# A fused convolution, attention and routing layer on eight cores: the first half of the input in two quarters, a fourth filter buffer, late exponentials, a moved sum

## The chip, the cores and the metric

The kernel runs on the eight cores of one Trainium2 chip. Each core computes its own 1024 of the 8192 rows of the output; the cores exchange nothing, and every core reads all weights. The metric is the device time of the slowest core, in microseconds (us). PE is TensorE, DVE is VectorE, ACT is ScalarE, POOL is GpSimd and SP is SyncE, which issues most of the DMAs. Each engine works through its own instructions in order and waits on semaphores; SP does the same with its DMA issues.

## The reference

The input `x` has 8192 rows (two sequences of 4096) of 4096 values. In short:

```
xn  = layernorm(x)
q,k,v = split(conv1d(xn, conv_w[3, 4096, 3072], 'SAME') + conv_b)      # 1024 columns each
qh,kh,vh = q@wq+bq, k@wk+bk, v@wv+bv                                   # 16 heads of 64
p   = softmax(causal(qh*scale @ kh^T)) in blocks of 128 rows;  o = (p@vh)@wo+bo
s   = o @ proj_w + proj_b                                              # back to 4096 columns
w   = top-8 of 64 softmax(xn @ router_w^T);  f = xn*sum(w) + w@expert_bias
out = x + s * silu(f)
```

## The kernel before, in words

**Rows and variants.** The 1024 rows of a core are split into 512 even and 512 odd ones, each in four tiles of 128 rows: tiles 0 to 3 hold the even rows, 4 to 7 the odd ones. The convolution of width 3 works on pairs of rows: from an even tile E and an odd tile O, transposed so that channels lie on the partitions, the kernel forms four bf16 variants of the input by adding and subtracting neighbours (two products on DVE for variants 1 and 2, one on POOL for variant 0, and variant 3 on POOL or DVE). With four matching filter variants, four matmuls per 128 channels replace the six that three taps on two rows would take.

**Input stage.** SP loads the eight tiles in halves of 1 MB (`HALF` gives the order 0, 4, 1, 5, then 2, 6, 3, 7). DVE takes the layernorm statistics (`ln_stats`, line 259, eight instructions of 512 columns a tile), ACT the square root (`ln_root`), DVE the coefficients (`ln_coef`, lines 277 and 278), ACT applies them in four quarters of 1024 columns (`ln_apply`). Then come 32 items, 16 for each half of the rows: an item transposes two blocks of 128 channels of two even and two odd tiles on PE (`tr`, line 222) into two of three PSUM banks, ACT copies them to SBUF, POOL adds the edge columns (lines 494 and 496) and the variants are written. One step later PE computes the router's logits of the item, and in the second half two steps later the matmuls of the first convolution chunk (`conv0`). The statistics of the second half's tiles are put between the items of the first, three an item, until `n_stat` is 32; items before that write variant 3 on POOL, the later ones on DVE. At step 16 POOL issues four small constant loads; at steps 13 and 15 the first two filter units are prepared.

**Convolution.** 24 chunks `p` of 128 output columns, each of eight units `g` of 512 channels; a unit is 16 matmuls of 128x512 (`conv_unit`). The right-hand side of a matmul is two runs of 256 columns, one for each half of the rows. `prep(n + LOOK)`, called before unit n, issues the 768 KB filter load on SP and turns the three taps into four bf16 variants, one instruction on ACT and three on DVE. The float32 filters lie in `NF` = 3 buffers used in turn, so SP can issue a load when the conversion three units back is done. After unit 7 of a chunk `evac(p)` combines the four PSUM banks: one instruction on ACT, then four products on DVE.

**Around it.** In chunks 8 and 16, eight units project the queries and the keys into `kh` (16 KB a partition); the queries are stored to DRAM from there (2 MB, on POOL's queue, `k_qsp`). In chunks 4 to 7 and 9 to 15 POOL copies weights, converted to bf16, through `cbuf`, four buffers in the space of `kh`. From chunk 16 on the attention scores of 16 blocks are computed in slots between the units; `at_exp` has four exponentials for each of two PSUM banks on ACT, `at_nrm` normalises on DVE, and `side_rest` puts them after the unit's matmuls and, at the last unit of a chunk, ahead of `evac`. At the end, 32 pieces of 1024 columns multiply `s` by the gate on DVE and add `x` on POOL (line 225 in both, `finish`); only the last piece adds on DVE, in two halves.

The order on each engine is the order of the calls in the program; there is no planner.

Of the kernel before, what the change touches and what calls it, by code (L numbers as in the profile page):

```python
# [79 lines left out]
def build_program():  # L80
# [6 lines left out]
    d_xe = din("xe", [32, 512])  # L87
# [8 lines left out]
    d_cst = din("cst", [128, 217])  # L96
# [13 lines left out]
    with contextlib.ExitStack() as es:  # L110
# [28 lines left out]
        t_edge = sb("tEdge", [128, 128], F32)  # L139
# [18 lines left out]
        fq = [f32v(B_F + 6144 * i, 1024) for i in range(NF)]  # L158
# [77 lines left out]
        VP = (3, 1, 2, 0)  # L236
        SLOT = (0, 2, 1, 3, 4, 6, 5, 7)
        HALF = ((0, 4, 1, 5), (2, 6, 3, 7))

        def xt(j):  # L240
            return xn[:, SLOT[j], :]

        k_x = [None] * 8
        for hf in range(2):
# [3 lines left out]
            if hf == 0:  # L248
                k_rw = SY.dma(S("sRW"), rwT.rearrange("p c e -> p (c e)"), d_rw)
# [42 lines left out]
        r32 = slice(0, 32)  # L292
        p_xe = bank(1)[r32, :]
        xs = {}

        def xe_mean():
            k = DV.do(lambda e: e.bn_stats(stats[r32, 384:390], xe), k_xe, tok=True)
            k = DV.do(lambda e: e.bn_aggr(t_mv[r32, 16:18], stats[r32, 384:390]), k, tok=True)
            xs["k"] = mm(p_xe[:, 0:2], t_blk, t_mv[r32, 16:18], True, True, k, k_c1, tok=True)

        def xe_var():
            k = tt(DV, t_xd[:, 0:1], t_mv[r32, 16:17], p_xe[:, 0:1], ALU.subtract, xs["k"])
            k = DV.do(lambda e: e.scalar_tensor_tensor(t_xd[:, 1:2], t_xd[:, 0:1], t_xd[:, 0:1],
                                                       t_mv[r32, 17:18], ALU.mult, ALU.add), k, tok=True)
            k = mm(p_xe[:, 4:6], t_blk, t_xd[:], True, True, k, tok=True)
            xs["k"] = act(t_sd[r32, 8:9], p_xe[:, 5:6], AF.Sqrt, k, k_tab, bias=t_eps[r32, :], scale=4.0)

        def xe_norm():
            k = DV.do(lambda e: e.reciprocal(t_rh[r32, 8:9], t_sd[r32, 8:9]), xs["k"], tok=True)
            k = DV.do(lambda e: e.tensor_scalar(t_nmh[r32, 8:9], p_xe[:, 0:1], t_rh[r32, 8:9], -1.0,  # L310
                                                ALU.mult, ALU.mult), k, tok=True)
            k = act(xe, xe, AF.Identity, k, bias=t_nmh[r32, 8:9], scale=t_rh[r32, 8:9])
            for z in range(4):
                xs["k"] = tr(PS[:, 32 * z:32 * z + 32], xe[:, 128 * z:128 * z + 128],
                             t_i128f[0:32, 0:32], k, tok=(z == 3))
# [13 lines left out]
        for i, j in enumerate(HALF[0]):  # L329
            ln_stats(j, xt(j), all_r, k_x[j], 0, 2)  # L330
            if i:
                coef(HALF[0][i - 1])
                apply(HALF[0][i - 1], range(4 if i < 3 else 2))
            c = 2
            if i == 0:
                xe_var()
                ln_stats(j, xt(j), all_r, k_x[j], 2, 4)
                xe_norm()
                c = 4
            k_sd = ln_var(j, all_r, ln_stats(j, xt(j), all_r, k_x[j], c, 8))  # L340
# [11 lines left out]
        ui = []  # L352
        nu = 0
# [10 lines left out]
        for kind, _, _ in stream:  # L364
            ui.append(nu % NU)
            nu += kind != "w"
        f_free = [[k_ed] for _ in range(NF)]
# [4 lines left out]
        def prep(n):  # L372
# [3 lines left out]
            f, u = n % NF, ui[n]  # L376
# [38 lines left out]
        def h2(a):  # L415
            return a.rearrange("p (h f) -> p h f", h=2)
# [4 lines left out]
        def conv0(n, cc):  # L421
# [5 lines left out]
            for v in (1, 2, 0, 3):  # L427
                k_m[v] = mm(h2(bank(v)), usl[u][:, v, cc, :], vreg[:, 2 * VP[v]:2 * VP[v] + 2, c, :],
# [4 lines left out]
        def conv_unit(n):  # L433
# [3 lines left out]
            for v in (1, 2, 0, 3):  # L437
                if g == 0:
                    PE.wait(b_free[v])
                for cc in range(4):  # L440
                    k_m[v] = mm(h2(bank(v)), usl[u][:, v, cc, :],
                                vreg[:, 2 * VP[v]:2 * VP[v] + 2, 4 * g + cc, :],
# [13 lines left out]
        late_act = {}  # L456
        late_dve = {}
        for i in range(12):
            late_act.setdefault(13 + i, []).append((HALF[1][i % 4], i // 4 + 1))

        items = [(hf, i) for hf in range(2) for i in range(16)]
        PE.wait(k_edge)
        for st_ in range(len(items) + 2):
            if st_ < len(items):
                hf, i = items[st_]
                e = st_ % 3
                cs = (2 * i, 2 * i + 1)
                bE, bO = bank(5 + rn % 3), bank(5 + (rn + 1) % 3)
                PE.wait(*ring[rn % 3])
                for cc in range(2):  # L470
                    for t in range(2):
                        j = 2 * hf + t
                        k_te = tr(bE[:, 256 * cc + 128 * t:256 * cc + 128 * t + 128],
                                  xt(j)[:, 128 * cs[cc]:128 * cs[cc] + 128], t_i128f[:],
                                  k_xn[j][cs[cc] // 8], tok=(cc == 1 and t == 1))
                PE.wait(*ring[(rn + 1) % 3])
                for cc in range(2):
                    for t in range(2):
                        j = 4 + 2 * hf + t
                        k_to = tr(bO[:, 256 * cc + 128 * t:256 * cc + 128 * t + 128],  # L480
                                  xt(j)[:, 128 * cs[cc]:128 * cs[cc] + 128], t_i128f[:],
                                  k_xn[j][cs[cc] // 8], tok=(cc == 1 and t == 1))

                def cc2(z):
                    return z.rearrange("p (c f) -> p c f", c=2)

                def vout(v):
                    return vreg[:, 2 * VP[v] + hf, cs[0]:cs[0] + 2, :]

                E0, E1 = esb[e][:, :, 0:256], esb[e][:, :, 1:257]  # L490
                O0, O1 = osb[e][:, :, 0:256], osb[e][:, :, 1:257]
                k_ec = act(E0, cc2(bE), AF.Copy, k_te, *eo_free[e])
                k_oc = act(O1, cc2(bO), AF.Copy, k_to)
                GP.do(lambda g, e=e, a=cs[0], s=2 * hf + 1: g.tensor_copy(
                    esb[e][:, :, 256:257], edge[:, a:a + 2, s:s + 1]), k_edge, *eo_free[e])
                k_p = GP.do(lambda g, e=e, a=cs[0], s=2 * hf: g.tensor_copy(
                    osb[e][:, :, 0:1], edge[:, a:a + 2, s:s + 1]), tok=True)
                if n_stat < 32:
                    tt(GP, vout(3), E0, E1, ALU.subtract, k_ec, k_p, tok=False)
                    ring[rn % 3] = [k_ec]  # L500
                else:
                    ring[rn % 3] = [tt(DV, vout(3), cc2(bE), E1, ALU.subtract, k_ec, k_p)]
                k_v0 = tt(GP, vout(0), O0, O1, ALU.subtract, k_ec, k_oc, k_p)
                tt(DV, vout(1), E0, cc2(bO), ALU.add, k_ec, k_oc, tok=False)
                k_v2 = tt(DV, vout(2), cc2(bO), E0, ALU.subtract)
# [5 lines left out]
                if st_ < 5:  # L511
                    apply(HALF[0][late_apply[st_][0]], [late_apply[st_][1]])
                for j, what in late_act.get(st_, ()):
                    if what == "root":
                        k_sd = ln_root(j, all_r, agg[j])
                        sq[j] = k_sd
                    else:
                        apply(j, [what])
                for _ in range(3):
                    if n_stat < 32:  # L520
# [582 lines left out]
```

How the kernel before makes its waits and increments, by code:

```python
    def wait(self, *toks):  # L50
        for t in toks:
            if t is None:
                continue
            s, v = t
            if self.got.get(s.h.name, 0) >= v:
                continue
            self.got[s.h.name] = v
            self.ops.append(lambda e, s=s, v=v: e.wait_ge(s.h, v))
# [1 line left out]
    def do(self, f, *toks, tok=False):  # L60
        self.wait(*toks)
        if not tok:
            self.ops.append(f)
            return None
        self.sem.n += 1
        self.ops.append(lambda e: f(e).then_inc(self.sem.h, 1))
        return (self.sem, self.sem.n)
# [1 line left out]
    def dma(self, sem, out, in_, *toks):  # L69
        self.wait(*toks)
        sem.n += 16
        self.ops.append(lambda e: e.dma_start(out=out, in_=in_).then_inc(sem.h, 16))
        return (sem, sem.n)
```

## Time and profile before

| | |
|---|---|
| three runs, us | 1083.48, 1271.87, 1111.2 (median 1111.2) |
| profiled execution, us | 1080.68 |
| its span on the slowest core; all cores | 1079.0; 1073.5 to 1079.0 |
| mean granted PE clock of the cores | 0.996 to 0.998 of full speed |
| PE busy | 1007.7 us (93%) |
| DVE busy | 723.7 us (67%) |
| ACT busy | 428.0 us (40%) |
| POOL busy | 240.7 us (22%) |
| DMA moved | 263.62 MB, 244 GB/s over the span |
| chain that ended last | PE 71%, DVE 11%, DMA 10% |

The profiled execution's own time is 1.7 us above its span. The times of three runs spread widely; the rows below are all from the one profiled execution, on its slowest core. Busy time of PE is modelled from the starts of pipelined matmuls, so a busy PE need not be at its peak, and some matmul records are missing.

### The profile page before, as it was taken

To read this page: it belongs to the slowest core of one execution; us is meant where nothing else is said; L and a number is where in the kernel's file an instruction comes from. 1 tells how busy PE (TensorE), PEld (TensorE's weight loads), DVE (VectorE), ACT (ScalarE), POOL (GpSimd) and SP (SyncE) were. 2 spreads that over 40 slices of the span, in tenths; PEclk is the share of its full clock that TensorE was granted. 3 is DMA by queue.
4 is the path that set the end of the run, shared out by engine and by line. 5 is a ranking of instruction groups with operands and counts; after the bars stand their busy time and mean duration, and the time that the engine had idled before them with its cause. 6 is when DMAs were issued, how large, how long until landed. Compare 5 with 4: busy or idle time off the path is not lost.

```text
span 1079.0 us, 16318 instructions; the slowest of 8 cores (1073.5 to 1079.0 us)
## 1 busy us (share of the span) xinstructions
PE 1007.7 (93%) x5172; PEld 463.8 (43%) x5172; DVE 723.7 (67%) x1066; ACT 428.0 (40%) x685; POOL 240.7 (22%) x299
## 2 busy tenths in 40 slices
PE   0568999999999999999999999999999999899997
PEld 0345544444444444444444444444444444433332
DVE  6798778767766247667676457776878654455555
ACT  4658534333322333333333255565655322044322
POOL 0465310001212001111111100011110100467774
PEclk9999999999999999999999999999999999999999
DMA  9943348779999687888888666767787798889873
GB/s 278 334 145 96 118 116 251 226 220 289 293 291 301 188 267 255 265 286 293 291 297 284 204 229 210 235 208 260 241 269 238 244 300 241 273 287 298 252 260 137
DMA packets 61560, 263.62 MB, mean 244 GB/s; under 512 B 7410, under 2 KB 7682, under 8 KB 59170
## 3 DMA queue, kind: packets, MB, share of 16 engines
q1 hardware_dynamic: 48756, 218.22, 62.7%
q0 software_dynamic: 12576, 44.24, 13.2%
q8 instruction: 43, 0.70, 0.3%
q14 instruction: 41, 0.34, 0.1%
q10 hardware_dynamic: 144, 0.11, 0.0%
HBM read 233.35 MB, written 29.38 MB: 243 GB/s over the span
## 4 chain that ended last, share of the span: by engine, by line
PE 71%; DVE 11%; DMA 10%; issue 4%; ACT 2%; SPq 1%; DVEq 0%; POOL 0%; ACTq 0%
PE PS L218 69%; DVE AL L225 9%; DMA AL<-cw 8%; DMA AL<-x 2%; PE PS L222 2%; DVE AL L259 2%; ACT AL L229 1%; ACT PS L231 1%; SPq L72 0%; DVEq L58 0%; DVE tNm L745 0%; DVE AL L1020 0%; DVE tMv L266 0%; DVE AL L918 0%; DVE tNmh L278 0%
## 5 line engine op out<-in xcount | busy, mean ns | idle before, releaser
L218 PE MATMUL PS<-AL 128*128 128x512 bf16 (+2 forms) x4608 | 944.7, 372 | 12.5 <-DVE AL L225 10.2
L218 PEld LDWEIGHTS PS<-AL 128*128 128x128 bf16 (+2 forms) x4608 | 416.9, 100 | 524.7 <-issue 57.3
L225 DVE TENSOR_TENSOR AL<-AL 128x512 bf16<-128x512 f32 (+1 forms) x582 | 405.3, 724 | 162.1 <-DMA AL<-cw 77.4
L229 ACT ACTIVATE AL<-AL 128x1024 bf16<-128x1024 f32 (+1 forms) x205 | 215.7, 1054 | 350.9 <-PE PS L218 234.3
L225 POOL TENSOR_TENSOR AL<-AL 128x512 bf16<-128x512 f32 (+1 forms) x74 | 117.0, 1587 | 94.6 <-ACT AL L229 61.0
L225 DVE TENSOR_TENSOR AL<-PS,AL 128x512 bf16<-128x512 f32 (+2 forms) x134 | 108.1, 808 | 27.9 <-ACT AL L229 15.1
L229 ACT ACTIVATE AL<-PS 128x512 f32<-128x512 f32 (+2 forms) x88 | 55.9, 669 | 59.2 <-PE PS L222 31.6
L1020 DVE SCALAR_TENSOR_TENSOR AL<-AL,tSc,PS 128x1024 f32<-128x1024 f32 x32 | 41.0, 1280 | 54.3 <-PE PS L218 54.3
L222 PE MATMUL PS<-tCst,AL 128*128 128x128 f32 (+2 forms) x272 | 40.5, 291 | 39.3 <-ACT AL L229 15.5
L229 ACT ACTIVATE AL<-AL,tScb 128x1024 f32<-128x1024 f32 x32 | 36.8, 1151 | 82.6 <-DVE AL L1020 82.6
L229 ACT ACTIVATE AL<-PS,tCst 128x512 bf16<-128x512 f32 (+1 forms) x56 | 36.5, 681 | 59.3 <-PE PS L218 59.3
L225 DVE TENSOR_TENSOR AL<-AL,PS 128x512 f32<-128x512 f32 (+1 forms) x80 | 54.1, 676 | 3.2 <-ACT AL L229 3.2
L222 PEld LDWEIGHTS PS<-tCst,AL 128*128 128x128 f32 (+2 forms) x272 | 32.6, 149 | 52.0 <-issue 48.6
L231 ACT ACTIVATE PS<-PS,tNm 128x128 f32<-128x128 f32 x128 | 43.4, 341 | 26.5 <-DVE tNm L745 26.5
L72 POOL DMA_DIRECT2D AL<-pw x16 | 8.5, 531 | 179.0 <-PE PS L218 179.0
L72 POOL DMA_DIRECT2D AL<-qhs x16 | 12.1, 754 | 153.0 <-PE PS L218 124.1
L259 DVE BATCH_NORM_STATS2 AL<-AL 128x6 f32<-128x512 f32 x64 | 40.1, 676 | 7.4 <-DMA AL<-x 7.3
L229 ACT ACTIVATE AL<-AL,tNmh,tRh 128x1024 f32<-128x1024 f32 (+1 forms) x33 | 39.7, 1224 | 12.5 <-DVE tNmh L278 11.6
L72 POOL DMA_DIRECT2D AL<-wo x8 | 4.3, 535 | 157.4 <-PE PS L218 157.4
L396 DVE CAST AL<-AL 128x1024 bf16<-128x1024 f32 x16 | 11.1, 693 | 36.4 <-PE PS L218 36.4
L694 POOL CAST AL<-AL 128x1024 bf16<-128x1024 f32 x24 | 26.3, 1096 | 6.6 <-DMA AL<-pw 6.6
L231 ACT ACTIVATION_READ_ACCUMULATOR PS<-PS,tNm 128x1 f32 x128 | 26.5, 207 | 0.0
(65 smaller groups left out, 249.6 us busy)
## 6 DMA issues: line engine op xcount, KB each, us to landing
AL<-cw SPq DMA_DIRECT2D x192, 768.0 KB, 6.3
AL<-x SPq DMA_DIRECT2D x16, 1024.0 KB, 27.7
AL<-x POOLq DMA_DIRECT2D x32, 512.0 KB, 7.2
out<-AL SPq DMA_DIRECT2D x31, 512.0 KB, 5.0
AL<-pw POOLq DMA_DIRECT2D x16, 512.0 KB, 8.1
AL<-pw SPq DMA_DIRECT2D x16, 512.0 KB, 6.2
wbs<-AL POOLq DMA_DIRECT2D x24, 256.0 KB, 7.1
AL<-wbs SPq DMA_DIRECT2D x24, 256.0 KB, 11.5
```

The lines of the kernel that those rows point to most:

```text
L72: self.ops.append(lambda e: e.dma_start(out=out, in_=in_).then_inc(sem.h, 16))
L218: return PE.do(lambda e: e.matmul(out, lhsT, rhs, start=start, stop=stop, skip_group_check=skip), *toks, tok=tok)
L222: return PE.do(lambda e: e.transpose(out, in_, ident), *toks, tok=tok)
L225: return eng.do(lambda e: e.tensor_tensor(out, a, b, op), *toks, tok=tok)
L229: return AC.do(lambda e: e.activation(out, in_, func, bias=bias, scale=scale), *toks, tok=tok)
L231: return AC.do(lambda e: e.activation(out, in_, func, bias=bias, scale=scale, accum_out=accum), *toks, tok=tok)
L259: k = DV.do(lambda e, c=c: e.bn_stats(stats[rows, s0 + 6 * c:s0 + 6 * c + 6], src[rows, 512 * c:512 * c + 512]), loads[c * len(loads) // 8 ...
L396: k1 = DV.do(lambda e: e.tensor_copy(uq[u], fq[f]), k, u_free[u], tok=True)
L694: k_cast[i % 4] = GP.do(lambda e: e.tensor_copy(cst[i % 2], cbuf[i % 4]), k_cld[i], k_copy[i % 2], tok=True)
L1020: z_tok[m] = DV.do(lambda e, i=i, t=t, sb0=sb0: e.scalar_tensor_tensor(gw[i], xg[i], t_sc[:, t:t + 1], bank2(sb0 + 2), ALU.mult, ALU.add), ...
```

## The change

The input is now worked off in three parts. Part 0 is tiles 0 and 4 alone, part 1 tiles 1 and 5, eight items each with four blocks of 128 channels of one even and one odd tile; part 2 is tiles 2, 3, 6 and 7 in 16 items as before. Only tiles 0 and 4 have their statistics ahead of the items. The other 48 statistics stand between the items by the list `STEPS`, the square roots one step after a tile's last statistic, the normalisations by the list `applies`. All 16 items of parts 0 and 1 write variant 3 on POOL. The variants are laid out so that the convolution's right-hand side is four runs of 128 columns (`h4`, `vset`). The edge rows become 48 instead of 32, the router's weights are loaded in two halves, behind tiles 4 and 1, the four constant loads move from step 16 to step 20, and both first filter units are prepared at step 15.

Filter buffer 3 lies in the upper half of the space of `kh`. It takes part in chunks 4 to 7 and 9 to 15 (`wide`); SP waits for the router's end, or for the store of the queries, before a load into it. `cbuf` has two buffers left, and the keys' or queries' first write waits for the fourth buffer's last reader.

At the last unit of a chunk the exponentials of the second bank and the normalisation come after `evac`. The sum of the piece before the last goes from POOL to DVE.

```diff
+                if j in (4, 1):
+                    h = len(k_rw)
+                    k_rw.append(SY.dma(S(f"sRW{h}"), rwT[:, 16 * h:16 * h + 16, :].rearrange("p c e -> p (c e)"),
+                                       d_rw[:, 1024 * h:1024 * h + 1024]))
...
-        for i, j in enumerate(HALF[0]):
-            ln_stats(j, xt(j), all_r, k_x[j], 0, 2)
...
+        j = HALF[0][0]
+        ln_stats(j, xt(j), all_r, k_x[j], 0, 2)
+        xe_var()
+        ln_stats(j, xt(j), all_r, k_x[j], 2, 4)
+        xe_norm()
+        k_sd = ln_var(j, all_r, ln_stats(j, xt(j), all_r, k_x[j], 4, 8))
+        j = HALF[0][1]
+        ln_stats(j, xt(j), all_r, k_x[j], 0, 2)
+        coef(HALF[0][0])
+        apply(HALF[0][0], range(4))
...
+        k_sd = ln_var(j, all_r, ln_stats(j, xt(j), all_r, k_x[j], 2, 8))
+        coef(j)
+        apply(j, [0])
...
+            wide = kind == "conv" and (4 <= p < 8 or 9 <= p < 16)
+            if wide and len(rot) == NF:
+                rot.insert(0, NF)
+            elif not wide and len(rot) > NF:
+                rot.remove(NF)
+            rot.append(rot.pop(0))
+            fi.append(rot[-1])
...
-            f, u = n % NF, ui[n]
+            f, u = fi[n], ui[n]
+            if f == NF:
+                SY.wait(rd["wm"] if p < 8 else k_qsp)
...
-                            vreg[:, 2 * VP[v]:2 * VP[v] + 2, 4 * g + cc, :],
+                    k_m[v] = mm(h4(bank(v)), usl[u][:, v, cc, :], vset(v, slice(0, 4), 4 * g + cc),
...
+        ORDER = HALF[0][2:] + HALF[1]
+        STEPS = (2, 2, 2, 2, 4, 4, 0, 0, 4, 4, 4, 5, 5, 5, 5, 0)
+        applies = {0: [(4, 1)], 2: [(4, 2)], 4: [(4, 3)], 5: [(1, 0)], 6: [(1, 1)], 7: [(5, 0)],
+                   8: [(5, 1)], 9: [(1, 2)], 10: [(5, 2)], 11: [(1, 3)], 12: [(5, 3), (2, 0)],
+                   13: [(6, 0)], 15: [(3, 0), (7, 0)]}
+        parts = [(0, i) for i in range(8)] + [(1, i) for i in range(8)] + [(2, i) for i in range(16)]
...
-                if n_stat < 32:
+                if pt < 2:
                     tt(GP, vout(3), E0, E1, ALU.subtract, k_ec, k_p, tok=False)
...
-                if st_ == 16:
+                if st_ == 20:
...
-                if st_ in (13, 15):
-                    prep((st_ - 13) // 2)
+                if st_ == 15:
+                    prep(0)
+                    prep(1)
...
-        cbuf = [f32v(B_KH + 4096 * i, 1024) for i in range(4)]
+        cbuf = [f32v(B_KH + 4096 * i, 1024) for i in range(2)]
...
+        def side_end(slot):
+            for n in range(NHB):
+                if s_at[n] + 1 == slot:
+                    at_exp(n, 1)
+                    at_nrm(n)
...
+                    side_rest(slot, g == UNITS - 1)
                 if g == UNITS - 1:
                     evac(p)
+                    if slot is not None:
+                        side_end(slot)
...
-                o_tok[m] = tt(GP, gw[i], gw[i], xg[i], ALU.add, m_tok[m], x_tok[m])
+                o_tok[m] = tt(GP if m < NM - 2 else DV, gw[i], gw[i], xg[i], ALU.add, m_tok[m], x_tok[m])
```

## Rows read from the trace of the kernel before

**Rows 1.** Waits of PE, whole span: engine, line, releaser, total us, times, longest.
```profile
PE PS L222 <- ACT AL L229: 15.5, 3, 8.2
PE PS L222 <- DVE AL L225: 15.4, 14, 1.9
```

**Rows 2.** Busy time by stretch; after the engines: granted clock, DMA share, GB/s.
```profile
9.60:39.66 30.06, 4.05 (x19) 3.28 (x20) 22.79 (x49) 16.37 (x21) 1.35 (x3) 1.00 1.00 334
39.66:89.51 49.85, 37.00 (x257) 22.94 (x255) 47.70 (x87) 33.57 (x51) 31.37 (x59) 0.97 0.56 189
94.54:149.62 55.08, 55.08 (x350) 30.58 (x350) 42.41 (x70) 30.45 (x43) 17.84 (x40) 1.00 0.22 75
...
406.99:600.87 193.88, 193.70 (x896) 87.47 (x896) 136.75 (x197) 62.18 (x62) 29.68 (x41) 1.00 0.84 279
```

**Rows 3.** DVE in order of time: start, us, instruction, idle before and releaser.
```profile
19.51 2.47 DVE L259 BATCH_NORM_STATS2 AL<-AL 128x6 f32<-128x512 f32 x4 [0.98 <-DMA AL<-x]
...
32.58 2.47 DVE L259 BATCH_NORM_STATS2 AL<-AL 128x6 f32<-128x512 f32 x4 [1.10 <-DMA AL<-x]
...
39.66 0.69 DVE L225 TENSOR_TENSOR AL<-AL,PS 128x512 bf16<-128x512 f32 x1 [3.15 <-ACT AL L229]
...
93.14 0.69 DVE L225 TENSOR_TENSOR AL<-PS,AL 128x512 bf16<-128x512 f32 x1 [1.75 <-POOL AL L496]
```

**Rows 4.** Groups of DVE instructions, 39.66 to 89.51: busy, mean ns, idle before.
```profile
L225 DVE TENSOR_TENSOR AL<-PS,AL 128x512 bf16<-128x512 f32 x21 | 14.2, 681 | 0.7 <-ACT AL L229 0.7
```

**Rows 5.** POOL in order of time, 15 to 110 us.
```profile
54.49 2.04 POOL L225 TENSOR_TENSOR AL<-AL 128x512 bf16<-128x512 f32 x2 [2.56 <-ACT AL L229]
...
90.44 0.69 POOL L72 DMA_DIRECT2D tI<-i  x1
```

**Rows 6.** ACT in order of time, 25 to 100 us.
```profile
36.60 1.24 ACT L229 ACTIVATE AL<-AL,tNmh,tRh 128x1024 f32<-128x1024 f32 x1 [0.68 <-DVE tNmh L278]
...
81.65 1.04 ACT L229 ACTIVATE AL<-AL 128x1024 bf16<-128x1024 f32 x1
```

**Rows 7.** DVE in order of time, query projection: first and sixth weight conversion.
```profile
354.83 0.69 DVE L396 CAST AL<-AL 128x1024 bf16<-128x1024 f32 x1 [2.76 <-PE PS L218]
...
372.10 0.69 DVE L396 CAST AL<-AL 128x1024 bf16<-128x1024 f32 x1 [2.76 <-PE PS L218]
```

**Rows 8.** PE in order of time, 150 us on.
```profile
405.05 1.02 PE L218 MATMUL PS<-AL 128*128 128x512 bf16 x4 [1.98 <-ACT AL L229]
406.99 83.04 PE L218 MATMUL PS<-AL 128*128 128x512 bf16 x384 [0.92 <-DVE AL L225]
...
649.39 0.61 PE L222 MATMUL PS<-tI,AL 128*128 128x128 bf16 x8
649.84 0.59 PE L218 MATMUL PS<-tMask,tI 128*128 128x512 bf16 x2
...
659.84 2.75 PE L218 MATMUL PS<-AL 128*128 128x512 bf16 x12 [1.20 <-DVE AL L225]
```

**Rows 9.** Waits of PE, 230 to 601 us.
```profile
PE PS L218 <- DVE AL L225: 2.2, 4, 0.9
```

**Rows 10.** POOL in order of time, 340 to 425 us: after the store of the queries.
```profile
395.96 1.52 POOL L72 DMA_DIRECT2D AL<-qhs  x2 [11.17 <-DMA qhs<-AL]
```

**Rows 11.** DVE in order of time, 376 to 412 us: conversion of unit (8,5).
```profile
385.91 2.09 DVE L225 TENSOR_TENSOR AL<-AL 128x512 bf16<-128x512 f32 x3 [1.36 <-PE PS L218]
```

**Rows 12.** The chain that ended last, end of chunk 16: start, us, what.
```profile
655.39 1.49 ACT PS L231 x8
```

**Rows 13.** Waits of PE, 601 to 830 us.
```profile
PE PS L218 <- DVE AL L225: 2.8, 4, 1.2
```

**Rows 14.** All engines in order of time, 1050 us to the end.
```profile
1071.31 2.34 POOL L225 TENSOR_TENSOR AL<-AL 128x1024 f32<-128x1024 f32 x1 [1.75 <-DVE AL L225]
...
1072.18 2.02 DVE L225 TENSOR_TENSOR AL<-AL 128x512 f32<-128x512 f32 x1
...
1074.90 0.69 DVE L225 TENSOR_TENSOR AL<-AL 128x512 f32<-128x512 f32 x1
```

More of the change, by code:

```diff
@@ L363, in build_program @@
                 slot += 1
-        for kind, _, _ in stream:
+        for kind, p, _ in stream:
+            wide = kind == "conv" and (4 <= p < 8 or 9 <= p < 16)
[5 more added lines that the diff above has]
+            fi.append(rot[-1])
             ui.append(nu % NU)
             nu += kind != "w"
-        f_free = [[k_ed] for _ in range(NF)]
+        f_free = [[k_ed] for _ in range(NF + 1)]
         u_free = [None] * NU
@@ L462, in build_program @@
+        parts = [(0, i) for i in range(8)] + [(1, i) for i in range(8)] + [(2, i) for i in range(16)]
         PE.wait(k_edge)
-        for st_ in range(len(items) + 2):
-            if st_ < len(items):
-                hf, i = items[st_]
+        for st_ in range(len(parts) + 2):
+            if st_ < len(parts):
+                pt, i = parts[st_]
                 e = st_ % 3
-                cs = (2 * i, 2 * i + 1)
+                nc_ = 4 if pt < 2 else 2
+                w = 512 // nc_
+                qs = (pt,) if pt < 2 else (2, 3)
+                cs = range(nc_ * i, nc_ * i + nc_)
@@ L490, in build_program @@
[L490 to L497, printed above, removed]
@@ L498, in build_program @@
-                if n_stat < 32:
+                for b_, o, slot_ in ((bE, 0, rn), (bO, 4, rn + 1)):
+                    PE.wait(*ring[slot_ % 3])
+                    for z, (c, q) in enumerate([(c, q) for c in cs for q in qs]):
+                        k = tr(b_[:, 128 * z:128 * z + 128], xt(o + q)[:, 128 * c:128 * c + 128],
+                               t_i128f[:], k_xn[o + q][c // 8], tok=(z == 3))
+                    if o == 0:
+                        k_te = k
+                k_to = k
@@ new lines, in cw, with cq @@
+                def cw(z):
+                    return z.rearrange("p (c f) -> p c f", c=nc_)
+                def cq(z):
+                    return z.rearrange("p c (q f) -> p c q f", f=128) if pt == 2 else z
+                def vout(v):
+                    z = vset(v, slice(2, 4) if pt == 2 else pt, slice(cs[0], cs[0] + nc_))
+                    return z.rearrange("p q c f -> p c q f") if pt == 2 else z
+                eb_, ob_ = cw(esb[e]), cw(osb[e])
+                E0, E1 = eb_[:, :, 0:w], eb_[:, :, 1:w + 1]
@@ new lines, in build_program @@
+                O0, O1 = ob_[:, :, 0:w], ob_[:, :, 1:w + 1]
+                k_ec = act(E0, cw(bE), AF.Copy, k_te, *eo_free[e])
+                k_oc = act(O1, cw(bO), AF.Copy, k_to)
+                GP.do(lambda g, o=eb_[:, :, w:w + 1], a=cs[0], n=nc_, s=2 * pt + 1: g.tensor_copy(
+                    o, edge[:, a:a + n, s:s + 1]), k_edge, *eo_free[e])
+                k_p = GP.do(lambda g, o=ob_[:, :, 0:1], a=cs[0], n=nc_, s=2 * pt: g.tensor_copy(
+                    o, edge[:, a:a + n, s:s + 1]), tok=True)
@@ L510, in build_program @@
                 k_eo[st_ % 2] = (k_ec, k_oc)
[L511 to L520, printed above, removed]
[L521 to L531 removed]
+                for j in roots.get(st_, ()):
+                    sq[j] = ln_root(j, all_r, agg[j])
+                for _ in range(STEPS[st_] if st_ < len(STEPS) else 0):
+                    j, c = ORDER[n_stat // 8], n_stat % 8
+                    k = ln_stats(j, xt(j), all_r, k_x[j], c, c + 1)
+                    if c == 7:
+                        agg[j] = ln_agg(j, all_r, k)
+                        roots.setdefault(st_ + 1, []).append(j)
+                    n_stat += 1
+                for j in roots.get(st_, ()):
+                    k_co[j] = ln_coef(j, all_r, sq[j])
+                for j, what in applies.get(st_, ()):
+                    apply(j, [what])
+                if st_ == 20:
                     for t, d in ((t_i128[:], d_i128), (t_mask4[:], d_mask4), (t_ones[64:128, :], d_ones)):
@@ L788, in side_rest @@
                     at_pts(n)
-                if s_at[n] + 1 == slot:
+                if s_at[n] + 1 == slot and not ends:
                     at_exp(n, 1)
@@ L818, in build_program @@
                 if slot is not None:
-                    side_rest(slot)
-                    slot += 1
+                    side_rest(slot, g == UNITS - 1)
                 if g == UNITS - 1:
                     evac(p)
+                    if slot is not None:
+                        side_end(slot)
+                if slot is not None:
+                    slot += 1
             elif kind != "w":
                 if g == 0:
-                    kh_free[0] = (rd["wm"] if kind == "q" else k_qsp, *k_cast)
+                    kh_free[0] = (rd["wm"] if kind == "q" else k_qsp, *k_cast, *f_free[NF])
                     pj_free = [rd["wm"], rd["wm"]]
```

186 lines of the change are left out of this document (76 added, 110 removed).

## The prediction

> **What bounds the kernel now.** I read first who TensorE (PE) waited for over the whole span [rows 1], then busy time by stretch [rows 2]. From 94.54 us on, PE runs almost without a gap: 55.08 of 55.08 us in the second half of the input stage, 193.70 of 193.88 us in a long convolution stretch [rows 2]. Its largest waits (fp32 transposes, 15.5 us behind ScalarE (ACT) and 15.4 behind VectorE) belong to the input stage before that. So after 94.54 an edit can only win back single stalls, and the question is what sets 94.54.
>
> That stretch is bound by VectorE (DVE). From the product of item 0 at 39.66 to that of item 16 at 89.51, DVE is busy 47.70 of 49.85 us and PE only 37.00; from 9.60 to 39.66 DVE is busy 22.79 of 30.06 [rows 2]. The input's DMA is at 334 GB/s until then, but over the next window it averages 0.56 of its time: the data has landed long before DVE has worked it off. So over 79.91 us (9.60 to 89.51) DVE works 70.49 and idles 9.42. An earlier start of the items helps only as far as it fills those 9.42 us or takes work from DVE.
>
> **1. Quarters.** Removed: the wait of item 0 for tiles 1 and 5. Chain of before: the last four statistics of tile 5 start at 32.58, item 0's first product at 39.66, 7.08 us later [rows 3]. Item 0 now needs tiles 0 and 4 alone; tile 4's last four statistics start at 19.51, so item 0's product comes at about 26.6, 13.1 us earlier. But the 16 statistics of tiles 1 and 5 are not gone: they now stand between the items, on the engine that is the bound. What DVE loses for good is five subtractions (items 11 to 15 wrote the fourth variant on DVE, now on POOL): 21 products of that form become 16 [rows 4], 5 x 0.68 = 3.4 us. POOL takes them at 2.04 us a pair [rows 5], and has room (31.37 of 49.85). DVE work up to item 16 is therefore 70.49 - 3.4 = 67.1 us.
>
> Idle time after the change, gap by gap: 0.98 for the input at 19.51, about 0.5 for the square root behind it (as before); 3.15 before the first product, same chain [rows 3]; 2.15 of small gaps as in the second window of [rows 2]. New ones: in steps 6 and 7 no statistics are issued, and item 8 waits for tile 5: from a normalisation's start to the product is 39.66 - 36.60 = 3.06 us [rows 3, 6], of which item 7's two products cover 1.36; with item 7's copies behind one more normalisation of 1.24 on ACT I estimate 2.8. At step 15 both filter preparations stand together before item 16: six DVE operations, 4.1 us at 0.68, against tile 7's normalisation chain of 3.06 with two conversions of filters in ACT's queue before the copy (2 x 1.04, [rows 6]); 1.1 us more. Sum 10.7. Item 16 comes at 9.60 + 67.1 + 10.7 = 87.4, against 89.51: a gain of 2.1.
>
> Moved with it: the four constant loads that POOL issued at step 16 now stand at step 20. Before, they sat in front of item 17's edge copies, DVE waited 1.75 us [rows 3, 5]. At step 20 PE is the bound and DVE has room (42.41 of 55.08), so I take the 1.75 as gained. Input stage: **3.9 us**. Ends: 7.8 if the 2.8 and 1.1 do not come; 0 if the filter adds collide with POOL's pair (2.04) and the moved loads stall the same.
>
> Edits costed at nothing: the router weights in two halves ahead of tiles 1 and 5 (1 MB at 334 GB/s, 3.2 us late for tile 5, to about 36; its statistics start at item 4, some 26.6 + 4 x 2.6 = 37.0 us, an item being two products of 0.68 and two statistics of 0.62; cover gone, DVE waits up to 3.2); 48 edge rows for 32; eight logit products of 128 columns for four of 256 (PE waits there anyway).
>
> **2. Runs of 128.** All 3072 convolution matmuls now read the moving operand as four runs of 128 columns instead of two of 256. The trace has no four-run case. Lower bound: units of the query projection, whose operand is one run, are 3.454 us apart ((372.10 - 354.83)/5, 16 matmuls each, [rows 7]), those of the convolution with two runs 193.88/56 = 3.462 [rows 2]: splitting once cost nothing readable. Upper bound: as if each run were a matmul of its own: eight bf16 transposes of 128 columns take 649.84 - 649.39 = 0.45 us [rows 8], so four take 0.225 against 193.88/896 = 0.2164, and 3072 x 0.0086 = 26 us. I take 0, since the two-run row is nearest.
>
> The Trainium skill speaks against this edit: Advanced Engine Details and Errata, section PSUM Cachelines, says that a non-contiguous access pattern slows matmuls significantly. The trace does not bear it out for two runs on the SBUF side, and the PSUM side stays one run; by the rule the third rival would hold, and its bound of 1099 would stand in the place of the sum below.
>
> **3. Fourth filter buffer**, chunks 4 to 7 and 9 to 15. SP may run one more load ahead. What it can cover are PE's stalls there: between 230 and 601 us four of 2.2 us behind DVE [rows 9] and one of 2.0 behind ACT. All but 1.3 of this lies at the end of chunk 8 (1.98 and 0.92 at 405 and 407, [rows 8]); the 1.3 is inside the wide chunks, where transfers average 279 GB/s against 334 in the input [rows 2], so that lateness comes in bursts that one unit of 3.46 us can cover: gain **1.3**. At the end of chunk 8, where the 2 MB store of the queries runs, a wait is added: SP holds the load of (9,0) until that store has landed, at about 395.9 [rows 10]; before, it was free when (8,5)'s filters were converted, at 388.0 [rows 11]. Behind it on SP stand all later filter loads; ACT, DVE, then the evacuation of chunk 8, then PE wait for them. But the store and (8,7)'s load share less in the meantime, and four loads leave at once afterwards. I take 0; ends: gain 2.9, loss 1.6. Copying through two buffers instead of four: the load waits for the cast before last, one copy step ago; POOL is busy 29.68 of 193.88 us [rows 2]. Nothing; uncovered, it delays a copy that is read only by the last two projections.
>
> **4. Exponentials behind the evacuation.** Three chunk ends (16, 18, 20). Four exponentials, 1.49 us, stand before the evacuation's first ACT operation, and PE stalls 1.20 [rows 8, 12]; between 601 and 830 four such stalls total 2.8, one of 0.2 not of this kind [rows 13]. Gain **2.6**. Late next: the normalised scores, after the evacuation's four products instead of before (about 2.7 us later); the transposes that read them stand one unit of 3.46 us further on, so it stays covered by some 0.7. If not, the gain is 0.
>
> **5. Sum at the end on DVE.** POOL's add of 2.34 us at 1071.31 goes; beside it a 512-column add on DVE took 2.02, alone 0.69 [rows 14]. DVE gains 1.33 and gets an add of about 1.2 (two halves). Gain **0.2**; ends 0 and 1.3, the latter if the last store was queued behind the one before.
>
> **Sum.** 3.9 + 1.3 + 2.6 + 0.2 = 8.0. The profiled execution took 1080.7 us (span 1079.0), so I expect **1072.7**. The median of the three runs shown, 1111.2, is 30 us above it, the lowest 1083.5; the working is against the profiled one. Ends of the parts: 7.8 + 4.2 + 2.6 + 1.3 = 15.9 gives 1065; all at their worst, 0 and a loss of 1.6, gives 1082.
>
> **Rivals.** (a) The quarters buy nothing: DVE's gaps in the first items and the collision at step 15 eat the 3.9; the change does not do what it says. For it: DVE busy 96% from 39.66 on. 1080.7 - 4.1 = 1076.6. (b) The whole 13.1 us of earlier start arrive, because DVE's order had slack that the window hides. Against it: the same row. With 1.75, 1.3, 2.6 and 0.2: 1061.7. (c) Four runs slow each convolution matmul; at 8.6 ns, 26 us: 1072.7 + 26 = 1098.7, slower than before. It decides from 2.6 ns per matmul on (8.0 us over 3072), the break-even. For it nothing in the trace; against it the two-run row.
>
> **Numbers.** Forecast 0.58, (a) 0.22, (b) 0.08, (c) 0.08, others 0.04. Range 1062 to 1090: it leaves out most of (c), half of (b) and some others, 0.15. Two per cent, 21.6 us, is about what a measurement tells from no change. Faster by more (under 1059) needs (b) and every good end: 0.06. Slower by more (over 1102) needs (c) above its price, or something unseen: 0.05. Within: 0.89.
>
> **What would show it.** Item 0's product near 26.6 and item 16's near 87, DVE busy over 85% between; PE dense from about 90.6. Convolution units still 3.46 us apart (else (c)). No stall at the ends of chunks 16, 18, 20. Stalls inside 4 to 7 gone, that after chunk 8 within 1.6 of 2.9. Item 16 before 80 would make (b) right; at or after 89.5, (a).

## The result, and the profile after

| | before | after |
|---|---|---|
| runs beside each other, us | 1083.48, 1271.87, 1111.2, 1081.06 | 1075.73, 1076.21, 1075.41, 1076.55 |
| ratio, 95% interval | | 0.9942 [0.9918, 0.9966] |
| profiled execution, us; its span | 1080.68; 1079.0 | 1075.73; 1074.0 |
| spans of the eight cores | 1073.5 to 1079.0 | 1066.8 to 1074.0 |

Runs in which the cores of one die show a lower clock throughout are left out of every ratio and median here and below: 1271.87 and 1111.2 of before, and one of e3's four runs. The changed kernel is 0.58% faster. Against the other two runs of before (mean 1082.3) that is 6.3 us; 8.0 were summed. The time, 1076.0, lies 3.3 above the forecast of 1072.7 and inside the range of 1062 to 1090. The interval of the ratio reaches 2.6 us to either side and excludes 1, so the 21.6 us that the prediction named as what a measurement can tell was far too coarse. The time is also within 1 us of rival (a)'s 1076.6, but only by coincidence: the input stage, which by (a) gains nothing, did gain, as the next rows show.

The input stage came out almost as it was worked out. (Line numbers moved with the edits: in the changed kernel 219 is what 218 was, 223 is 222, 226 is 225, 230 is 229 and 268 is 259.) DVE of the slowest core (7), in order of time (start, us, instruction, idle before and releaser); it answers to [rows 3]:

```profile
18.94 2.47 DVE L268 BATCH_NORM_STATS2 AL<-AL 128x6 f32<-128x512 f32 x4 [0.23 <-DMA AL<-x]
...
26.61 0.69 DVE L226 TENSOR_TENSOR AL<-AL,PS 128x512 bf16<-128x512 f32 x1 [3.36 <-ACT AL L230]
...
47.73 0.69 DVE L226 TENSOR_TENSOR AL<-AL,PS 128x512 bf16<-128x512 f32 x1 [1.06 <-ACT AL L230]
...
50.79 0.69 DVE L226 TENSOR_TENSOR AL<-AL,PS 128x512 bf16<-128x512 f32 x1 [1.77 <-ACT AL L230]
...
87.20 0.68 DVE L226 TENSOR_TENSOR AL<-PS,AL 128x512 bf16<-128x512 f32 x1
```

Item 0's product stands at 26.61, item 16's at 87.20, and the two idle times between, 1.06 before item 7 and 1.77 before item 8, are the gap that was estimated at 2.8. Busy time by stretch of the same core (stretch, length, then PE, weight loads, DVE, ACT, POOL, granted clock, DMA share, GB/s), which answers to [rows 2]:

```profile
9.60:26.60 17.00, 3.88 (x19) 3.35 (x20) 11.64 (x26) 8.84 (x13) 1.36 (x3) 1.00 0.98 321
26.60:87.20 60.60, 42.44 (x381) 33.54 (x379) 55.73 (x105) 37.28 (x56) 35.81 (x63) 0.81 0.64 219
```

DVE is busy 11.64 + 55.73 = 67.37 us up to item 16. The convolution, PE in order of time, answers to [rows 8]:

```profile
90.94 2.92 PE L219 MATMUL PS<-AL 128*64 128x256 f32 x16
...
207.73 190.10 PE L219 MATMUL PS<-AL 128*128 128x512 bf16 x880
...
403.15 234.72 PE L219 MATMUL PS<-AL 128*128 128x512 bf16 x1072 [5.33 <-ACT AL L230]
```

PE is dense from 90.94 (before 94.54). A stretch of 880 matmuls, 55 units, to 397.83 has no gap in it: the stalls inside the wide chunks are gone. And one stall is there that no row of before has: 5.33 us in front of unit 0 of chunk 9, written (9,0), where before had 1.98 and 0.92 [rows 8]. Waits of PE (engine, line, releaser, total us, times, longest), first 230 to 601 us, beside [rows 9], then 601 to 830, beside [rows 13]:

```profile
PE PS L219 <- ACT AL L230: 5.3, 1, 5.3
```
```profile
PE PS L223 <- DVE AL L226: 0.8, 2, 0.5
PE PS L219 <- DVE AL L226: 0.3, 1, 0.3
```

**Where the time stands, core 3 of before against core 7 of after.** PE dense: 3.60 earlier. At the end of chunk 8, before the stall: 405.05 - 1.98 = 403.07 against 403.15 - 5.33 = 397.82, so 5.25 ahead, 1.65 more. The stall: 5.33 against 2.90, 2.43 lost. From the first matmul of (9,0) to the first scores' mask matmul (the start of the attention scores, in chunk 16), after takes 234.56 us (403.15 to 637.71), before 233.12 less its 0.92 of stall (405.05 to 638.17), so 232.20: 2.36 lost with no stall in it. That leaves 0.46 ahead. Two more come from the ends of chunks 16 to 20 (200.3 us to 198.3 from there to chunk 22). Another 1.2 comes where the change touches nothing, in shorter waits of PE for DVE between 838 and 870, and 1.3 from the end of the kernel, 0.36 of it before the start of the last add and 0.98 behind it (step 5 below). Together 5.0, the difference of the spans. Where the 2.36 went is in the granted clock of the stretches behind the stall (columns as above):

```profile
397.80:403.10 5.30, 0.03 (x1) 0.00 (x0) 2.51 (x5) 1.64 (x2) 0.00 (x0) 0.95 0.98 274
403.10:406.60 3.50, 3.37 (x8) 1.01 (x9) 3.40 (x6) 1.06 (x1) 0.00 (x0) 0.50 1.01 332
406.60:410.10 3.50, 3.50 (x11) 1.31 (x10) 2.17 (x5) 0.05 (x1) 0.00 (x0) 0.60 1.09 311
410.10:413.60 3.50, 3.50 (x18) 1.57 (x17) 2.03 (x4) 1.10 (x2) 0.00 (x0) 1.00 0.78 228
```

PE is busy in all of the second and third, but at 0.50 and 0.60 of full speed: 8 and 11 matmuls where the fourth has 18. Core 1 of the same execution had two short stalls there (PE in order of time):

```profile
398.07 1.02 PE L219 MATMUL PS<-AL 128*128 128x512 bf16 x4 [1.91 <-ACT AL L230]
400.01 32.32 PE L219 MATMUL PS<-AL 128*128 128x512 bf16 x149 [0.92 <-DVE AL L226]
```

Its clock stayed at 1.00, and its span is 1066.8. The cores part here: 0, 2, 4 and 7 have one stall of 5.3 to 5.9 us and the lower clock behind it, and spans of 1072.5 to 1074.0; the other four have 1.9 to 2.4 and 0.92, and spans of 1066.8 to 1069.7. The slowest core is the time.

**How the stall comes about**, ACT of core 7 in order of time:

```profile
391.36 1.06 ACT L230 ACTIVATE AL<-AL 128x1024 bf16<-128x1024 f32 x1 [6.19 <-DMA AL<-cw]
...
396.60 1.06 ACT L230 ACTIVATE AL<-AL 128x1024 bf16<-128x1024 f32 x1 [4.18 <-DMA AL<-cw]
...
401.37 1.06 ACT L230 ACTIVATE AL<-AL 128x1024 bf16<-128x1024 f32 x1 [3.72 <-DMA AL<-cw]
402.34 0.67 ACT L230 ACTIVATE AL<-PS,tCst 128x512 f32<-128x512 f32 x1
```

POOL sees the query store landed at 391.08 (beside [rows 10]), and SP has waited 10.7 us for the same store (POOL in order of time, then the waits of SP from 370 to 410):

```profile
391.08 1.52 POOL L72 DMA_DIRECT2D AL<-qhs  x2 [11.54 <-DMA qhs<-AL]
```
```profile
SPq L58 <- DMA qhs<-AL: 10.7, 1, 10.7
```

The conversion at 391.36 is that of (8,7), whose load was already on its way. The next two, (9,0) and (9,1), start 5.24 and 10.01 us after it, where PE wants one every 3.46. The evacuation of chunk 8 is queued on ACT behind the conversion at 401.37, and PE waits for it. The DMA engines were not full in these two stretches (columns as above; before had 1.04 and 279 GB/s from 396.0 to 400.6):

```profile
391.10:396.60 5.50, 5.50 (x28) 2.46 (x26) 1.98 (x3) 1.06 (x2) 1.50 (x2) 1.00 0.77 206
396.60:401.40 4.80, 1.23 (x6) 0.38 (x4) 1.99 (x4) 1.08 (x2) 0.00 (x0) 1.00 0.93 236
```

On cores 1, 3, 5 and 6, with the shorter stalls, the same two conversions come 2.9 to 3.8 us apart. Why the loads are slower on the other four isn't traced.

### The profile page after: what moved, and what is told of

Read it like the earlier page. It is cut to its first block, busy times and chain, and to the rows that moved or that the text cites. A ratio compares the mean times of both kernels' runs of the same rounds, so it can differ in the third digit from the quotient of the medians.

```text
span 1074.0 us, 16562 instructions; the slowest of 8 cores (1066.8 to 1074.0 us)
## 1 busy us (share of the span) xinstructions
PE 1015.8 (95%) x5300; PEld 476.8 (44%) x5300; DVE 721.3 (67%) x1062; ACT 428.3 (40%) x685; POOL 243.6 (23%) x303
## 4 chain that ended last, share of the span: by engine, by line
PE 80%; DVE 7%; DMA 6%; issue 3%; ACT 3%; DVEq 0%; SPq 0%; POOL 0%; ACTq 0%; POOLq 0%
PE PS L219 77%; DVE AL L226 5%; DMA AL<-cw 4%; PE PS L223 3%; DVE AL L268 2%; ACT AL L230 1%; DMA AL<-x 1%; DMA qhs<-AL 1%; ACT PS L232 1%; DVE tNm L766 0%; DVEq L58 0%; SPq L72 0%; POOL AL L226 0%; DVE tNmh L287 0%; DVE tRr L779 0%
## 5 line engine op out<-in xcount | busy, mean ns | idle before, releaser
L219 PE MATMUL PS<-AL 128*128 128x512 bf16 (+4 forms) x4736 | 948.7, 368 | 10.1 <-ACT AL L230 5.6
L219 PEld LDWEIGHTS PS<-AL 128*128 128x128 bf16 (+3 forms) x4736 | 426.8, 103 | 520.5 <-issue 54.8
L226 DVE TENSOR_TENSOR AL<-AL 128x512 bf16<-128x512 f32 (+2 forms) x583 | 406.0, 725 | 158.9 <-PE PS L219 99.0
L226 POOL TENSOR_TENSOR AL<-AL 128x512 bf16<-128x512 f32 (+1 forms) x78 | 119.6, 1541 | 85.6 <-ACT AL L230 58.1
L226 DVE TENSOR_TENSOR AL<-PS,AL 128x512 bf16<-128x512 f32 (+2 forms) x129 | 105.1, 814 | 31.5 <-ACT AL L230 20.9
L223 PE MATMUL PS<-tCst,AL 128*128 128x128 f32 (+2 forms) x272 | 44.3, 310 | 29.6 <-ACT AL L230 11.3
L223 PEld LDWEIGHTS PS<-tCst,AL 128*128 128x128 f32 (+2 forms) x272 | 35.6, 159 | 38.9 <-issue 35.9
L72 POOL DMA_DIRECT2D AL<-qhs x16 | 12.1, 754 | 151.5 <-PE PS L219 126.8
```

What stands on the lines that cost most here:

```text
L72: self.ops.append(lambda e: e.dma_start(out=out, in_=in_).then_inc(sem.h, 16))
L219: return PE.do(lambda e: e.matmul(out, lhsT, rhs, start=start, stop=stop, skip_group_check=skip), *toks, tok=tok)
L223: return PE.do(lambda e: e.transpose(out, in_, ident), *toks, tok=tok)
L226: return eng.do(lambda e: e.tensor_tensor(out, a, b, op), *toks, tok=tok)
```

## The experiments

Theory T: the wait that SP gained ahead of (9,0) makes the stall and, on the cores that it hits hard, the lower clock. Rival R: the wait is harmless, and the fourth buffer's extra loads in flight, or the changed convolution itself, cost the time. Intervals are of the ratio to the kernel before on the same chip (median 1080.92 us with the first four runs below, 1082.1 with the others).

**e5_wait_alone**, the kernel before with nothing but the wait:

```diff
+                if (p, g) == (9, 0):
+                    SY.wait(k_qsp)
```

> The kernel before, with one wait added: SP holds the load of unit (9,0) until the store of the queries has landed; still three filter buffers. Theory T (the added wait on SP costs the stall after chunk 8, and where that stall is over 5 us the granted clock falls behind it): PE's stall at the end of chunk 8 grows from about 2.9 to 5 us or more on some cores, the granted clock over the next 25 us is below 0.9 there, and the time is 2 to 6 us above the kernel before. Rival R (the wait is harmless; the fourth buffer lets more loads run at once against the store): stalls as before, 2.9, and the time of the kernel before within 1 us.

1086.13, 1.0047 [1.0032, 1.0061]: 5.1 us slower than before, inside T's 2 to 6. Three buffers and two runs of 256 are as before here, so R falls as the cause of this loss. Cores 0, 3, 5 and 6 have first stalls of 4.05 to 4.53 us, granted clocks of 0.86 to 0.93 over 395 to 420, and spans of 1078.9 to 1084.6; the other four have first stalls of 1.77 to 2.29, clocks of 0.93 to 1.00, and spans of 1073.8 to 1074.8. From PE's dense start to the first scores' mask matmul the first group takes 545.1 to 547.3 us, the second 541.1 to 542.6; before takes 541.6 to 544.9. Core 3 and then core 1, the stretch 395 to 420 and PE's wait in it:

```profile
395.00:420.00 25.00, 19.99 (x80) 8.16 (x78) 14.87 (x24) 6.79 (x8) 1.43 (x3) 0.86 0.83 247
```
```profile
395.00:420.00 25.00, 22.32 (x103) 9.81 (x102) 17.29 (x27) 8.31 (x9) 0.55 (x1) 1.00 0.89 283
```
```profile
PE PS L218 <- ACT AL L229: 4.3, 1, 4.3
```
```profile
PE PS L218 <- ACT AL L229: 1.8, 1, 1.8
```

80 matmuls against 103 in the same 25 us: 23 x 0.216 = 5.0 us, near the 5.1 lost in time. Only 2.3 of that is stall (5.01 on core 3, 2.68 on core 1); the rest is clock. (The spans of these two cores are 9.7 apart; the other 4.7 us lie elsewhere, 1.8 of them in a later dense start of core 3.)

**e3_store_in_halves**, the changed kernel with the wait made short: the upper half of the queries is projected and stored first, and SP waits for that half alone.

```diff
-                SY.wait(rd["wm"] if p < 8 else k_qsp)
+                SY.wait(rd["wm"] if p < 8 else k_qs0)
...
+                if kind == "q" and g == 3:
+                    k_qs0 = GP.dma(S("sQS0"), d_qh[:, 0:4096], kh[:, 4:8, :].rearrange("p c t -> p (c t)"), k_kh)
...
-                        k_qsp = GP.dma(S("sQS"), d_qh, kh.rearrange("p c t -> p (c t)"), k_kh)
+                        k_qsp = GP.dma(S("sQS"), d_qh[:, 4096:8192], kh[:, 0:4, :].rearrange("p c t -> p (c t)"), k_kh)
```

> The changed kernel, the queries stored in two halves: the half that lies where the fourth buffer goes is projected and stored first, and SP waits for that half alone. The fourth buffer still serves chunk 9. T: the wait is over before SP comes to it, the stall after chunk 8 is at most 2.9 and perhaps gone, no clock below 0.95 there on any core, and the time is 5 to 7 us under the changed kernel's 1076: 1069 to 1071. R: the stall of 5.3 stays on some cores, 1075 to 1077.

1070.15, 0.9906 [0.9884, 0.9928], as T expected. Seven cores have no stall at the end of chunk 8, core 7 one of 0.47, and the clock is 1.00 on all eight. Core 2, PE and ACT in order of time:

```profile
369.82 100.53 PE L219 MATMUL PS<-AL 128*128 128x512 bf16 x464
```
```profile
390.62 1.06 ACT L230 ACTIVATE AL<-AL 128x1024 bf16<-128x1024 f32 x1 [1.71 <-DMA AL<-cw]
393.82 1.06 ACT L230 ACTIVATE AL<-AL 128x1024 bf16<-128x1024 f32 x1 [2.14 <-PE PS L219]
394.78 0.67 ACT L230 ACTIVATE AL<-PS,tCst 128x512 f32<-128x512 f32 x1
```

The last conversion ahead of the evacuation now waits for PE and not for a load. The 2.9 us of stall that the prediction kept as the good end of that place are gone too. But this edit does two things: it shortens SP's wait, and it moves half of the store some 14 us away from the end of chunk 8. The store in halves with three buffers wasn't run, so which of the two removes the last 2.9 is open.

**e2_no_fourth_buffer**, the changed kernel with three buffers throughout.

```diff
-            wide = kind == "conv" and (4 <= p < 8 or 9 <= p < 16)
+            wide = False
```

> The changed kernel without a fourth filter buffer anywhere (input in quarters, late exponentials and the moved sum stay). T: after chunk 8 as in the kernel before (2.9, no clock drop), and the stalls of 1.1 us inside chunks 4 to 7 come back: 1071 to 1073, less than the changed kernel's 1076, so the fourth buffer as placed costs net 3 to 5 us. R: the same. If the fourth buffer is a net gain: 1077 or more.

1074.91, 0.9941 [0.9921, 0.9962], not told from the changed kernel's 0.9942. T's 1071 to 1073, a net cost of 3 to 5 us, was missed. In its profiled execution the stalls behind chunk 8 are 0.9 to 3.3 us and the clock 1.00, as T had it, and the spans end at 1069.7; but the others of its five runs reach spans of 1072.1 to 1076.1, untraced. The stalls of 1.1 us inside chunks 4 to 7 didn't come back on most cores: 0 to 0.2 us on seven, 0.8 on one. In the kernel before they were 0 to 0.2 us on seven cores and 1.1 on core 3, the one that was profiled for the prediction.

**e1_from_chunk_10**, the fourth buffer not in chunk 9, so without the wait.

```diff
-            wide = kind == "conv" and (4 <= p < 8 or 9 <= p < 16)
+            wide = kind == "conv" and (4 <= p < 8 or 10 <= p < 16)
```

> The changed kernel, the fourth buffer from chunk 10 instead of 9, so the wait on the store of the queries comes long after it has landed. T and R both expect the stall after chunk 8 back at 2.9 and no clock drop, some 1070 to 1071; if the stall stays at 5.3 on four cores both are wrong and it is the earlier arrival at chunk 8 that meets other traffic.

1074.87, 0.9941 [0.9923, 0.9959]; some 4 us above what T gave. No stall of 5.3 is left, as T and R had it: stall totals per core are 1.4 to 3.7 us. But the clock over 395 to 420 is 0.93 on five cores, those with totals of 3.1 to 3.7, where no drop was expected; from PE's dense start to the first mask matmul these take 543.3 to 543.9 us, in e3 538.1 to 538.7. So the end of chunk 8 can lose clock without SP's wait as well. The profiled execution, 1072.95, is the lowest of the four; in the others, which reach 1076.69, the longest cores have spans of 1072.7 to 1075.0 where it has 1071.1. What held those isn't traced, so the rest of the miss stays open.

**e7_quarters_alone**, the changed kernel's quarters alone: three buffers (`wide = False` as in e2), the exponentials and the normalisation ahead of `evac` (shown), the sum on POOL.

```diff
-                    side_rest(slot, g == UNITS - 1)
+                    side_rest(slot, False)
...
-                    if slot is not None:
-                        side_end(slot)
```

> The input in quarters alone: no fourth filter buffer, exponentials ahead of the evacuation, the sum of the piece before the last on POOL. My step 1: PE dense 3.6 to 3.9 us earlier than in the kernel before, stall after chunk 8 as there; 3 to 4.5 us under it, 1076.5 to 1078. Rival (the earlier start is given back at chunk 8 or later): within 1 us of the kernel before.

1080.11, 0.9977 [0.9958, 0.9997]. PE is dense at 89.8 to 91.1 on the eight cores, before at 91.9 to 94.5; the medians, 90.4 and 93.9, are 3.5 apart. The time shows 2.5 by the ratio; its interval, 0.3 to 4.5, holds both the 3 to 4.5 that was expected and the rival's 1 and less, so the time doesn't decide. The traces show the earlier start on every core, and part of it given back on some: cores 5 (the slowest) and 7 stall for 3.1 and 4.2 us at the ends of other chunks, where no core of before loses more than 1.5 in its trace.

**e9_exps_ahead**, e3 with the same two edits, the exponentials ahead again.

> The queries stored in two halves, and the exponentials and the normalisation put back ahead of the evacuation at the ends of chunks 16, 18 and 20. My step 4: two stalls of 1.2 us and one small one come back, the time is 1.9 to 2.6 us above the run with the halves alone. Rival: DVE's part of the evacuation is what counts and the order on ACT does not matter, less than 0.7 us.

1073.04, 0.9908 [0.9887, 0.993], against e3's 0.9906: the times don't tell them apart. The traces do. Waits of PE from 601 to 830, core 4 of this kernel and core 2 of e3:

```profile
PE PS L219 <- DVE AL L226: 4.1, 4, 1.3
```
```profile
PE PS L219 <- DVE AL L226: 1.0, 2, 0.7
```

The stalls of 1.20 at the ends of chunks 16 and 18 are back on all eight cores. From the first scores' mask matmul to that of the eleventh block, a stretch with both stalls in it, every core takes 126.8 to 127.0 us here and 124.1 to 124.3 in e3: 2.7 on each, so the rival falls.

**e6_half_steps**, e3 with the statistics spread evenly, none of the steps 6 and 7 empty.

```diff
-        STEPS = (2, 2, 2, 2, 4, 4, 0, 0, 4, 4, 4, 5, 5, 5, 5, 0)
+        STEPS = (2, 2, 2, 2, 4, 4, 2, 2, 4, 4, 4, 4, 4, 4, 4, 0)
```

> The queries stored in two halves (as in the run before) and two statistics each in steps 6 and 7, one less in steps 11 to 14. Theory D (the input stage is bound by DVE, and its idle time of 2.8 us at items 7 and 8 can be filled): item 16's product comes 2 to 2.8 us earlier, near 85, and the time falls by as much, to 1068 to 1069. Rival P (the stage is bound by the chain through PE, ACT and POOL, so filled gaps open elsewhere): item 16 stays within 0.7 us of 87 and the time within 1 us of 1071.

1067.39, 0.9861 [0.9843, 0.9878]. Item 16 on the slowest core (6):

```profile
84.76 0.68 DVE L226 TENSOR_TENSOR AL<-PS,AL 128x512 bf16<-128x512 f32 x1
```

That is 2.4 earlier than after's 87.20, but e3's slowest core had it at 85.83, so single cores mislead by a us or more. PE is dense at 87.6 to 88.9 on the eight cores, in e3 at 89.8 to 91.4: 2.3 earlier in the mean, near the 2.8 of idle time that could be filled. The time fell by 4.9 by the ratios (uncertain by 3), more than the 2 to 2.8 expected. So DVE's time still sets the input's end, and theory P fails.

**e8_half_steps_pool**, e6 with one more product in every second item of parts 0 and 1 moved from DVE to POOL.

```diff
+                if pt < 2 and i % 2:
+                    tt(GP, vout(1), cq(E0), cq(O1), ALU.add, k_ec, k_oc, tok=False)
```

> As the last, and variant 1 of every second item of parts 0 and 1 is added on POOL instead of DVE (eight products of 0.6 us from start to start leave DVE, POOL gets eight of 1.02). D: item 16 a further 4 to 4.8 us earlier, near 80.5, the time near 1064 to 1065. P: POOL's longer items or the chain hold it, item 16 no earlier than 84 and the time not below 1067.

1066.08, 0.9845 [0.9826, 0.9864]: the fastest of all, 16.8 us under before, though not told from e6. The edit also skips that product on DVE (not shown). Core 6 of e6 and then of e8, from item 0 to item 16, and item 16 of e8:

```profile
26.60:84.76 58.16, 40.63 (x382) 31.80 (x380) 55.47 (x105) 37.00 (x57) 35.86 (x63) 0.87 0.67 226
```
```profile
26.60:81.36 54.76, 40.62 (x380) 32.37 (x378) 50.75 (x96) 36.37 (x55) 44.00 (x71) 0.87 0.71 243
...
81.36 0.69 DVE L226 TENSOR_TENSOR AL<-PS,AL 128x512 bf16<-128x512 f32 x1
```

Item 16 is 3.4 earlier, and PE's dense start 2.5 in the mean of the cores, less than the 4 to 4.8 expected if DVE alone were the limit: POOL is busy 44.00 of 54.76, and DVE now idles 54.76 - 50.75 = 4.0 us where it idled 2.7. That suggests that the bound is passing from DVE to the chain between ACT, POOL and DVE; no run tests it.

## Why the prediction was right and wrong

**The parts by ratio**, in us of 1081, each against its term of the sum:

| part | from | summed | measured |
|---|---|---|---|
| quarters | e7 | 3.9 | 2.5 (3.5 in the traces) |
| exponentials and sum at the end | e2 less e7 | 2.8 | 3.9 |
| fourth buffer as placed | after less e2 | 1.3 | -0.1 |
| fourth buffer with the short wait | e3 less e2 | | 3.8 |

The first is uncertain by 2 us, the differences by some 3. The first two rows add up to 6.4 against 6.7; the third is what is missing from the 8.0. In the two traces the terms are sharper: 3.6 from the input (3.9 summed), 1.65 up to the end of chunk 8 (1.3), 4.8 lost there (0), 2.0 at the ends of chunks 16 to 20 (2.6), 1.3 at the end (0.2), and 1.2 that no term has. The third row fits e5's 5.1 and the fourth row's 3.8 if the buffer itself gains some 4 to 5 us, so that as placed it and the wait cancel; with uncertainties of 3 us that is a consistent reading, not a measurement.

**Step 3 failed.** The prediction named the place, the chain (SP, the later loads, ACT, the evacuation, PE) and the two forces, and then wrote: "I take 0; ends: gain 2.9, loss 1.6." The loss was 2.43 us of stall, beyond its end, and 2.36 us of lower clock that no end contained: 4.8 us on core 7, out of the 5.25 that it was ahead, and 5.1 in e5, where the wait stands alone. Two errors made the 0. The counterforce didn't come. That the store shares less brought little: POOL sat idle 11.0 to 12.0 us for it on the eight cores, 11.2 to 12.6 before. That "four loads leave at once afterwards" didn't help PE: they came about 5 us apart on core 7, at a DMA share of 0.77 and 0.93. And a row of the core profiled was read as if it were all eight: the wait costs little on four cores (in e5 their spans are 1074.3 on average) and much on the others (1082.0), and the slowest of eight sets the time. The same holds for the 1.3 of gain: 1.1 of it stood in chunks 4 to 7 on core 3 alone. With the wait off its path e3 gains 3.8 over e2, near 1.3 plus the 2.9 of the good end, and takes 538.1 to 538.7 us from PE's dense start to the first mask matmul where before took 541.6 to 544.9; how much of that is the buffer and how much the earlier half of the store is open. Chunks 4 to 7 behaved as said: 55 units without a gap.

**Step 1 held, with some luck in its terms:** product of item 0 at 26.61 (about 26.6), DVE work 67.37 (67.1), idle before item 8 of 2.83 (2.8), item 16 at 87.20 (87.4), PE dense at 90.94 (90.6). The 26.6 is two deviations that cancel: tile 4's last statistics start 0.57 earlier than summed, and the chain behind them takes 7.67 instead of 7.08. The 1.1 of idle time at step 15 didn't come; DVE goes from the filter preparations into item 16's product without a gap, and small gaps elsewhere made up for half of it. The sentence behind it, that earlier starts count only as far as they fill DVE's idle time, is what e6 and e8 then used. Rival (b), 13.1 us, and rival (a), nothing, fell with item 16's place, although the time came out at (a)'s. Not foreseen was the granted clock there, 0.81 (0.97 before), with PE's work stretched thinner; PE was not the limit.

**Step 2 held:** 190.10/55 = 3.456 us a unit with four runs, 3.462 with two [rows 2], 3.454 with one [rows 7]. Rival (c) is out by the trace alone. The Trainium skill's sentence (Advanced Engine Details and Errata, section PSUM Cachelines) that any non-contiguous access pattern slows matmuls significantly doesn't describe the SBUF side here: the three units differ by 0.2%.

**Step 4 held:** stalls of 1.20 are gone, and the 200.3 us after the first mask matmul became 198.3: 2.0 where 2.6 was summed. The named successor didn't fail: the transposes behind the three moved normalisations, at 660.61, 722.43 and 784.73, wait for nothing. Other waits for DVE took the rest: 1.1 us in that stretch, of which before had 0.5. **Step 5 was mis-sized:** 0.2 was summed, 1.34 measured, which is the good end of 1.3 with its reason, that the last store was queued behind the one before. From the first gate matmul to the start of the last add the stretch took 133.63 us instead of 133.99. From there to the end of the span it took 3.1 instead of 4.1, on the eight cores 3.0 to 3.5 where before and e7, with the sum on POOL, have 4.1 to 4.2. All engines in order of time, beside [rows 14], then the last store on SP, of before and after:

```profile
1067.55 1.23 DVE L226 TENSOR_TENSOR AL<-AL 128x1024 f32<-128x1024 f32 x1
...
1069.48 0.69 DVE L226 TENSOR_TENSOR AL<-AL 128x512 f32<-128x512 f32 x1
```
```profile
1075.66 0.34 SPq L72 DMA_DIRECT2D out<-AL  x1
```
```profile
1071.64 0.34 SPq L72 DMA_DIRECT2D out<-AL  x1
```

The add of 512 columns that took 2.02 us beside POOL's add takes 0.69 with none there. The last three stores leave SP 1.40 and 1.39 us apart; before, they left 0.55 and 1.39 apart, and the last one took 3.3 us to the end of the span instead of 2.4.

## What to carry to other kernels

A wait put into a queue that feeds everything is priced at the moment when it ends: count the loads behind it, their spacing while the queue drains, and what stands behind the last of them on each engine, and let the bad end of the range be that whole sum. Free a borrowed buffer in the order in which it is needed (here its half of the store first) before asking whether the buffer is worth having. Look at the cores separately wherever the metric is the slowest: a wait that is harmless on four of eight still sets the time, and a stall that is read on one core may not be there on the others.

## What the runs showed of the hardware

After one stall of 5.3 us PE's granted clock was 0.50 (its lower level, 1.2 GHz) for the next 3.5 us and 0.60 for another 3.5, although PE was busy in them, and that cost 2.4 us beside the stall. Two stalls of 1.9 and 0.92 us left it at 1.00 on core 1 of the same execution; in e5 first stalls of 4.05 to 4.53 gave 0.86 to 0.93 over 25 us, but core 7, with 1.89 and 0.92, also had 0.93, so the length of the stall alone doesn't decide it. The kernel before had 0.93 there too, on cores 6 and 7 (first long stalls of 2.52 and 2.41). Which cores are hit seems not to be fixed: in the four runs of the changed kernel, of which one is traced, the longest core was 7, 7, 0 and 1.
